# One fused attention and mixture-of-experts block: a reordered beginning, and split F32R products for the later expert slots

## The chip, the cores and the metric

One core of a Trainium2 chip runs one program. The metric is the device time in microseconds (us) of one execution; three runs of the kernel before are shown.

## What is computed

Eight sequences of 256 rows of 256 numbers (`x`, float32) pass through two layers, each with a residual. The first is linear attention with 16 heads of 16 and a decay per head, in chunks of 128 rows; the second sends each row to the one best of 8 experts.

```python
# attention, on n = layernorm(x)
q, k, v = silu(n @ Wq), silu(n @ Wk), silu(n @ Wv)          # 16 heads of 16
D       = exp(ld * (i - j)) for i >= j, else 0              # per head, 128 x 128
o_chunk = (q k^T * D) v + (q S) * exp(ld * (i + 1))         # S: state of the chunk before
S_new   = exp(ld * 128) * S + (k * exp(ld * (127 - i)))^T v
gate    = (n @ Wg1) @ Wg2
x       = x + (rmsnorm_per_head(o * sigmoid(gate)) * norm_w) @ Wo
# experts, on m = layernorm(x)
e, p    = argmax, max over experts of sigmoid(m @ router_w)
x       = x + p * ((silu(m @ gate_w[e]) * (m @ up_w[e])) @ down_w[e])
```

`gate_w` and `up_w` are 256x512 for each expert, `down_w` is 512x256.

## The kernel before

The program is written by hand for each engine: one instruction list each for SyncE (`sp`), GpSimd (`pool`), ScalarE (`act`), VectorE (`dve`) and TensorE (`pe`), in the order of their calls. Engines meet only through named semaphores: `reached(eng, name, n)` waits for a count, and `ready`, `freed` and `landed` do the same for an expert slot.

**Beginning.** Constants and weights are made ready. GpSimd loads `log_decay` to all partitions (`ld_row`, L326) and builds the index tables, the identity and the head masks. ScalarE issues the loads of `w_r`, Wv, Wo, `nw`, `w_g1` and eight copies of Wg2 (L503 to L510), then spreads `ld_row` to `ld_exp` (L587). VectorE writes `decay_log` over `decay`, 128x2048 (L919), ScalarE takes its exponential (L592) and GpSimd cuts it to the causal half (L367). VectorE splits Wq and Wk together into a high part in F32R and the rest (`split_weights`, L732 and L717), and Wg2, Wg1 and Wv after them.

**Pairs.** A pair is one sequence, two chunks of 128 rows (`t` = 0, 1); there are NP = 8. For each, VectorE takes statistics (`ln1_stats`), GpSimd the root (`ln1_root`), ScalarE writes the normalised rows (`ln1_rows`, L516). TensorE turns them (`x_turn`, L1155), and multiplies: `q_proj`, `k_proj`, `v_proj` (three F32R passes each, all under L1144: high x high, high x low, low x high), `g_narrow` and `g_wide`, `scores` (L1232), `state_product`, `pv` (L1256), `head_sums`, `root_turn` (L1281), `attn_out` (L1292). VectorE multiplies scores by the decay (`apply_decay`, L813), gates (`gate`), takes the root per head in eight small steps and `head_root` (L860), and adds the residual (L878). `choose` picks the expert of pair p, `ranks` and `place` give each row its place in `sorted_rows` in memory, and GpSimd writes it there (`sort`). The orders interleave pair n with n - 1 and n + 1.

**Slots.** Sorted rows are worked off in 23 slots of 128 rows, each with one expert. Slots 0 to 4 (EARLY = 5) are known after six pairs (`early_table`), the others after all eight (`counts`, `late_table`). SyncE loads a slot's rows (`load_xs`, L308) once the buffer is free: after `few` (L998, L999) and `xs1` (`x1_out`, L635) of two slots before. TensorE then does `xs_turn` (L1352), `gate2` (L1362), `up2` (L1370), `h_turn` (L1378) and `down` (L1388), all in F32, for gate, up and down with the expert's weights read from SBUF at an offset in a register. ScalarE does `xsT_out` (L623), `h_silu` (L630), `x1_out` and `hT_out` (L640), VectorE `hidden` (L1005), `keep_few` and `combine` (L1012), GpSimd the indirect store (L458). Slots 0 to 5 are written out among the last work of pair 7; from FIRST = 6 on a loop runs two slots a turn. Before slot 5's rows are loaded, `fill_ends` must have written the padding rows (L315 on SyncE, L343 on GpSimd).

TensorE's order per slot in the loop:

```python
expert_pipeline(pe, [(gate2, 0), (h_turn, -1), (up2, 0), (xs_turn, 1), (down, -1)])
```

`weights_of` (L1340) reads the offset into a register; it is called behind the other waits of gate2, up2 and down.

Of the kernel before, what the change touches and what calls it, by code (L numbers as in the profile page):

```python
# [5 lines left out]
ALU = mybir.AluOpType  # L6
# [8 lines left out]
P = 128  # L15
# [19 lines left out]
def lightning_block(nc, x, log_decay, wq, wk, wv, wo, wg1, wg2, norm_w, router_w, gate_w, up_w, down_w, out):  # L35
# [28 lines left out]
    with ExitStack() as ctx:  # L64
# [17 lines left out]
        w_hi = sb("w_hi", [P, KC, 2 * D + VR], F32R)  # L82
        w_lo = sb("w_lo", [P, KC, 2 * D + VR], F32R)
# [20 lines left out]
        ld_row = sb("ld_row", [P, H])  # L104
        ld_exp = sb("ld_exp", [P, D])
# [28 lines left out]
        gT = [sb(f"gT{i}", [P, KC, N]) for i in range(2)]  # L134
# [4 lines left out]
        ogT = [sb(f"ogT{i}", [P, KC, N]) for i in range(2)]  # L139
# [9 lines left out]
        w_g2 = probs[1][:, 0, 0:2, :].rearrange("p c t -> p (c t)")  # L149
# [3 lines left out]
        junk = ld_exp  # L153
# [44 lines left out]
        xsT = [gT[i][:, :, 0:P] for i in range(2)]  # L198
# [3 lines left out]
        yo = [kT[i][:, 0, :] for i in range(2)]  # L202

# [4 lines left out]
        SB = [S[:, 512 * j:512 * j + 512] for j in range(4)]  # L208

# [27 lines left out]
        FIRST = EARLY + 1 + (EARLY + 1) % 2  # L237
        assert (SLOTS - 1) % 2 == 0
# [17 lines left out]
        def _(sp):  # L256
# [68 lines left out]
        def _(pool):  # L325
            pool.dma_start(ld_row[:, :], log_decay.rearrange("(a h) -> a h", a=1).broadcast_to([P, H])).then_inc(sem("ld_in"), 16)  # L326
# [1183 lines left out]
```

## Time and profile before

| | us |
|---|---|
| median of 3 runs | 300.58 |
| lowest, highest | 299.87, 301.35 |
| the profiled execution | 299.08 |
| its span, first to last instruction | 297.4 |

```profile
span 297.4 us, 6461 instructions
PE 264.4 (89%) x1932; PEld 186.2 (63%) x1933; DVE 149.9 (50%) x452; ACT 114.6 (39%) x271; POOL 79.4 (27%) x159
PE   0278999999999999989688989999999999999970
DVE  1885478888888888778535521212211321132120
ACT  0676335454545455431433322233224322432320
```

PE is TensorE's products, PEld its weight loads, DVE VectorE, ACT ScalarE, POOL GpSimd; SPq, ACTq and the like are the queues that issue. The lines of digits are the span in 40 slices, each digit the busy share in tenths. A product's end is modelled, so durations of neighbouring products overlap; differences of starts are safer. An idle time in brackets names what ended it; "issue" is time in which the engine waited for nothing that the profile shows, register reads among it.

### The profile page before, as it was taken

What the parts mean: (1) busy time and instruction counts of PE and PEld (TensorE: products, weight loads), DVE (VectorE), ACT (ScalarE), POOL (GpSimd) and SP (SyncE); (2) the same over time, 40 slices, a digit from 0 to 9 for tenths busy, and PEclk for the clock granted to TensorE, in tenths of its full rate; (3) what the DMA queues carried; (4) which work ended last, traced back from release to release, by engine and by line L of the source; (5) the groups of instructions that cost most, each with busy time, mean ns of one, the idle gap of its engine ahead of it and who ended that gap; (6) DMA issues with size and microseconds to landing.
All of it is one profiled execution on the core that took longest, in us unless ns stands there. A gap on an engine that the chain in (4) does not pass through costs nothing.

```text
span 297.4 us, 6461 instructions
## 1 busy us (share of the span) xinstructions
PE 264.4 (89%) x1932; PEld 186.2 (63%) x1933; DVE 149.9 (50%) x452; ACT 114.6 (39%) x271; POOL 79.4 (27%) x159
## 2 busy tenths in 40 slices
PE   0278999999999999989688989999999999999970
PEld 0177888888787878776354546556655656565540
DVE  1885478888888888778535521212211321132120
ACT  0676335454545455431433322233224322432320
POOL 6216305060616161421107511121121112111211
PEclk9999999999999999999999999999999999999996
DMA  7900600717171770601102521111111020112000
GB/s 173 335 8 3 231 3 5 246 38 248 40 247 39 250 238 13 220 32 40 37 2 91 178 80 39 55 50 26 38 37 42 27 53 25 54 31 55 15 2 0
DMA packets 18968, 24.90 MB, mean 84 GB/s; under 512 B 2895, under 2 KB 13664, under 8 KB 18944
## 3 DMA queue, kind: packets, MB, share of 16 engines
q1 hardware_dynamic: 15184, 18.91, 20.5%
q0 software_dynamic: 2144, 4.99, 5.0%
q10 hardware_dynamic: 1616, 0.68, 0.8%
q8 instruction: 14, 0.23, 0.3%
q14 instruction: 10, 0.08, 0.1%
HBM read 19.05 MB, written 6.45 MB: 86 GB/s over the span
## 4 chain that ended last, share of the span: by engine, by line
PE 71%; issue 9%; DVE 6%; ACT 3%; ACTq 3%; DMA 2%; POOL 2%; SPq 2%; POOLq 0%; DVEq 0%
PE OT L1388 12%; PE S L1362 12%; PE S L1370 11%; PE S L1144 6%; PE S L1232 6%; PE AO L1292 4%; DVE probs L813 3%; PE XT L1144 3%; PE OT L1256 3%; PE S L1378 3%; ACTq L510 2%; PE XT L1270 2%; PE S L1352 2%; PE S L1188 2%; DMA vx<-sorted_rows 2%
## 5 line engine op out<-in xcount | busy, mean ns | idle before, releaser
L1005 DVE SCALAR_TENSOR_TENSOR probs<-S,vx,probs 128x512 f32<-128x512 f32 x23 | 17.3, 751 | 70.2 <-PE S L1370 69.2
L458 POOL DMA_INDIRECT out<-kT,tok_u x23 | 22.7, 988 | 101.9 <-DVE kT L1012 101.3
L1362 PE MATMUL S<-w_exp,gT 128*128 x92 | 44.3, 604 | 3.2 <-issue 2.3
L1388 PE MATMUL OT<-w_exp,qb 128*128 x184 | 44.0, 382 | 2.2 <-issue 2.2
L640 ACT ACTIVATE qb<-S 128x512 f32<-128x512 f32 x23 | 13.7, 597 | 81.1 <-PE S L1378 81.1
L1370 PE MATMUL S<-w_exp,gT 128*128 x92 | 43.4, 594 | 0.0
L813 DVE TENSOR_TENSOR probs<-S,decay 128x1024 f32<-128x1024 f32 x32 | 37.7, 1216 | 4.3 <-PE S L1232 4.3
L1388 PEld LDWEIGHTS OT<-w_exp,qb 128*128 128x128 f32 x184 | 33.2, 190 | 7.8 <-issue 4.2
L452 POOL DMA_INDIRECT sorted_rows<-pay,pos x16 | 16.4, 1025 | 44.8 <-DVE pos L914 41.5
L1362 PEld LDWEIGHTS S<-w_exp,gT 128*128 128x128 f32 x92 | 15.8, 189 | 18.2 <-issue 16.8
L1012 DVE SCALAR_TENSOR_TENSOR kT<-OT,few,xn 128x256 f32<-128x256 f32 x23 | 11.1, 483 | 24.8 <-PE OT L1388 24.8
L1370 PEld LDWEIGHTS S<-w_exp,gT 128*128 128x128 f32 x92 | 15.8, 190 | 11.6 <-issue 11.5
L1256 PE MATMUL OT<-probs,vx 128*32 128x128 f32 x512 | 20.6, 279 | 1.1 <-DVE probs L813 0.7
L1378 PEld LDWEIGHTS S<-ident,probs 128*128 128x128 f32 x92 | 11.5, 141 | 11.7 <-issue 11.6
L1232 PE MATMUL S<-qb,kT 32*128 32x256 f32 x256 | 18.3, 399 | 0.5 <-DVE probs L813 0.5
L568 ACT ACTIVATE sqT<-hroot 128x512 f32<-128x512 f32 x8 | 5.0, 629 | 30.1 <-DVE hroot L860 30.1
L1256 PEld LDWEIGHTS OT<-probs,vx 128*32 128x32 f32 x512 | 12.1, 109 | 7.0 <-DVE probs L813 2.9
L630 ACT ACTIVATE probs<-S,vx 128x512 f32<-128x512 f32 x23 | 15.7, 681 | 0.4 <-PE S L1362 0.4
L1292 PE MATMUL AO<-w_o,onT 128*128 128x265 f32 x64 | 15.7, 388 | 0.0
L1232 PEld LDWEIGHTS S<-qb,kT 32*128 32x128 f32 x256 | 11.9, 184 | 3.6 <-DVE probs L813 2.1
L1352 PEld LDWEIGHTS S<-ident,vx 128*128 128x128 f32 x46 | 6.2, 141 | 12.2 <-issue 9.8
L1378 PE MATMUL S<-ident,probs 128*128 128x128 f32 x92 | 13.8, 273 | 0.0
(207 smaller groups left out, 454.2 us busy)
## 6 DMA issues: line engine op xcount, KB each, us to landing
w_exp<-in_L_ffn_gate_w SPq DMA_DIRECT2D x8, 512.0 KB, 3.7
w_exp<-in_L_ffn_up_w SPq DMA_DIRECT2D x8, 512.0 KB, 5.6
w_exp<-in_L_ffn_down_w SPq DMA_DIRECT2D x8, 512.0 KB, 7.1
vx<-sorted_rows SPq DMA_DIRECT2D x23, 134.0 KB, 2.1
xin<-in_L_attn_x SPq DMA_DIRECT2D x8, 256.0 KB, 2.9
sorted_rows<-pad_row POOLq DMA_DIRECT2D x5, 134.0 KB, 2.9
sorted_rows<-pad_row SPq DMA_DIRECT2D x4, 134.0 KB, 2.3
out<-kT,tok_u POOLq DMA_INDIRECT x23, 2.4
```

The lines of the kernel that those rows point to most:

```text
L452: pool.indirect_dma_start(out=sorted_rows, out_offset=bass.IndirectOffsetOnAxis(ap=pos[p % 2][:, t:t + 1], axis=0), in_=pay[p % 2][:, t, : ...
L458: pool.indirect_dma_start(out=out_rows, out_offset=bass.IndirectOffsetOnAxis(ap=tok_u[s.half][:, 0:1], axis=0), in_=yo[s.half], in_offset= ...
L813: nc.vector.tensor_tensor(probs[t][:, c, :, :].rearrange("p (j a) s -> p j (a s)", a=2), S[:, :].rearrange("p (j x) -> p j x", j=4)[:, :, ...
L1005: nc.vector.scalar_tensor_tensor(out=hh[s.half], in0=SB[1], scalar=xs[s.half][:, ROOT:ROOT + 1], in1=sg[s.half], op0=ALU.mult, op1=ALU.mul ...
L1144: ins = nc.tensor.matmul(dst, lhs, rhs, start=(i == 0), stop=(i == len(pairs) - 1))
L1232: ins = nc.tensor.matmul(SB[j][:, c * 2 * P:(c + 1) * 2 * P], kT[p % 2][r, c, t * P:(t + 1) * P], qb[p % 2][r, :, c, t * P:(t + 1) * P], s ...
L1256: ins = nc.tensor.matmul(OT[32 * j:32 * j + 32, cols], vx[p % 2][:, t, c * QS + j, a, :], probs[t][:, c, 2 * j + a, :], start=(a == 0 and ...
L1292: ins = nc.tensor.matmul(o[:, 0:AW], onT[:, c, t * P:(t + 1) * P], w_o[:, c, :], start=(c == 0), stop=(c == KC - 1))
L1362: ins = nc.tensor.matmul(SB[0], xsT[s.half][:, c, :], w_exp[:, bass.ds(w + c * F, F)], start=(c == 0), stop=(c == KC - 1))
L1370: ins = nc.tensor.matmul(SB[1], xsT[s.half][:, c, :], w_exp[:, bass.ds(w + (KC + c) * F, F)], start=(c == 0), stop=(c == KC - 1))
L1378: ins = nc.tensor.transpose(SB[2][:, c * P:(c + 1) * P], hh[s.half][:, c * P:(c + 1) * P], ident[:])
L1388: ins = nc.tensor.matmul(OT[:, 0:D], hT[s.half][:, c, :], w_exp[:, bass.ds(w + GU + c * D, D)], start=(c == 0), stop=(c == FC - 1))
```

## The change

Constants: GpSimd makes the identity first. `log_decay` comes as one row of 16 (`ld_one`) on ScalarE's queue, and TensorE spreads it to 128 partitions (`spread_ld`) and Wg2 to eight blocks (`spread_wide`), so that one load of Wg2 is left. Loads: Wv goes to SyncE's queue behind Wk, and the loads of x(2) and of the experts wait for Wv. The first rows are normalised on VectorE (`first_rows`); `decay_log`, its exponential and the causal cut go in halves; Wq and Wk are split one after the other; `vx` is zeroed by VectorE. Orders of all engines at the beginning change, with ten short `warm_up` products on TensorE between the first steps. `ogT` and `gT` have one buffer in place of two; pair 0's gate goes to another PSUM bank (`G`).

Pairs and early slots: some orders change (`head_root` ahead of `place`, `q_out` ahead of `spread_roots`, and for pair 7 the root steps ahead of `choose`, `counts` ahead of `h_turn(slot(1))`, `xs_turn(slot(0))` ahead of `head_sums`, `early_counts` ahead of `state_product`, early_table steps 6 to 8 ahead of the last `apply_decay`).

Slots from 6 on (`SPLIT = FIRST`): ScalarE copies the slot's gate and up weights to F32R (`g_high`, `u_high`), VectorE subtracts for the low part (`g_low`, `u_low`) and for the rows (`xs_low`), and TensorE makes each of gate and up from six F32R products. All register reads stand ahead of the waits. Cut to its core:

```diff
+        SPLIT = FIRST
+        def weights_of(eng, value_load, s):
+            if s.known():
+                eng.wait_ge(sem("slot_w"), 1 if s.index() < EARLY else 2)
+            settle(eng)
+            return value_load(slot_w[0:1, bass.ds(s.index(), 1)], min_val=0, max_val=(E - 1) * EW)
...
-            for i in range(P // HD):
-                act.dma_start(w_g2[i * HD:(i + 1) * HD, :], wg2).then_inc(sem("w_g2_in"), 16)
+            act.dma_start(w_g2, wg2).then_inc(sem("w_g2_in"), 16)
...
+            def g_high(s):
+                held["w"] = weights_of(act, nc.scalar.value_load, s)
+                freed(act, "gate2_ps", s, back=1)
+                nc.scalar.activation(wx_hi[:, 0:KC * F], w_exp[:, bass.ds(held["w"], KC * F)], ACT.Copy).then_inc(sem("g_high"), 1)
...
-            expert_pipeline(act, [(hT_out, -1), (h_silu, 0), (x1_out, 0), (xsT_out, 1)])
+            expert_pipeline(act, [(g_high, 1), (hT_out, -1), (h_silu, 0), (xsT_out, 1), (u_high, 1), (x1_out, 0)])
...
+            def first_rows():
+                reached(dve, "ln1_pow", 1)
+                reached(dve, "ln1_mv", 1)
+                for t in range(2):
+                    ins = nc.vector.tensor_scalar(xn[0][:, t, :], xin[0][:, t, :], mv1[0][:, t, 0:1], rs1[0][:, t:t + 1],
+                                                  ALU.subtract, ALU.mult)
+                ins.then_inc(sem("xn_first"), 1)
...
+            def xs_low(s):
+                ready(dve, "xsT", s)
+                freed(dve, "up_ps", s)
+                nc.vector.tensor_tensor(xs_lo[s.half], SB[3][:, 0:D].rearrange("p (c t) -> p c t", c=KC),
+                                        xs_hi[s.half].bitcast(F32), ALU.subtract).then_inc(sem("xs_low"), 1)
+            def g_low(s):
+                held["w"] = weights_of(dve, nc.vector.value_load, s)
+                ready(dve, "g_high", s, extra=-SPLIT)
+                nc.vector.tensor_tensor(wx_lo[:, 0:KC * F], w_exp[:, bass.ds(held["w"], KC * F)],
+                                        wx_hi[:, 0:KC * F].bitcast(F32), ALU.subtract).then_inc(sem("g_low"), 1)
...
-            expert_pipeline(dve, [(hidden, 0), (keep_few, 0), (combine, -1)])
+            expert_pipeline(dve, [(g_low, 1), (xs_low, 1), (hidden, 0), (keep_few, 0), (combine, -1), (u_low, 1)])
...
+            def split_passes(dst, s, cols, low_ready):
+                for c in range(KC):
+                    nc.tensor.matmul(dst, xs_hi[s.half][:, c, :], wx_hi[:, cols(c)], start=(c == 0), stop=False)
+                ready(pe, "xs_low", s, extra=-SPLIT)
+                for c in range(KC):
+                    nc.tensor.matmul(dst, xs_lo[s.half][:, c, :], wx_hi[:, cols(c)], start=False, stop=False)
+                low_ready()
+                for c in range(KC):
+                    ins = nc.tensor.matmul(dst, xs_hi[s.half][:, c, :], wx_lo[:, cols(c)], start=False, stop=(c == KC - 1))
+                return ins
...
             def down(s):
+                w = weights_of(pe, nc.tensor.value_load, s)
                 ready(pe, "hT", s)
                 freed(pe, "yo", s, back=1)
...
-                w = weights_of(s)
```

VectorE's new order at the beginning: `clear_values`, `widen_ld`, `ln1_stats(0)`, `decay_log(0)`, `repeat_blocks`, `decay_log(1)`, `head_constants`, `first_rows`, `split_narrow`, Wq split, Wk split, `x_low(0)`, `split_values`, `ln1_stats(1)`, `centre_output`, `split_wide`, `keys_decayed(0)`, `narrow_low(0)`, `apply_decay(0, 0, 0)`, `x_low(1)`, `apply_decay(0, 0, 1)`. TensorE's: `spread_ld`, `spread_wide`, `x_turn(0)`, `q_proj(0)`, `k_proj(0)`, `v_proj(0)`, `g_narrow(0)`, `k_turn(0)`, `scores(0, 0)`, `x_turn(1)`, `turn_wo`, `g_wide(0)`, `state_product(0)`, `q_proj(1)`, `scores(0, 1)`. ScalarE's: its loads, `k_decays`, `ld_cols`, `exp_table`, `q_decays`, `decay_exp(0)`, `xT_out(0)`, `decay_exp(1)`, `k_out(0)`, `q_out(0)`, `v_out(0)`, `ln1_rows(1)`, `narrow_out(0)`. On GpSimd `ln1_root(1)` stands ahead of the causal cut.

## Rows read from the trace of the kernel before

**Rows 1.** Busy time by stage: window, length, busy us (instructions) of each engine

```profile
core 0: us, PE busy (x) PEld busy (x) DVE busy (x) ACT busy (x) POOL busy (x), PEclk, DMA share, GB/s
0.00:25.76 25.76, 10.01 (x59) 8.64 (x60) 13.73 (x37) 12.68 (x25) 10.99 (x30) 1.00 0.52 149
16.26:19.60 3.34, 3.33 (x16) 3.34 (x16) 3.20 (x14) 2.20 (x4) 0.00 (x0) 1.00 0.00 0
25.76:130.40 104.64, 103.83 (x1217) 86.70 (x1216) 84.51 (x237) 52.13 (x140) 34.84 (x88) 1.00 0.39 132
130.40:185.57 55.17, 48.08 (x274) 29.29 (x275) 27.51 (x109) 16.30 (x39) 14.91 (x22) 1.00 0.21 63
185.57:279.60 94.03, 94.03 (x353) 56.48 (x353) 21.82 (x64) 31.28 (x64) 15.73 (x16) 1.00 0.14 40
```

**Rows 2.** Timeline of TensorE in one slot: start, us, engine, line, operation

```profile
220.84 1.98 PE L1362 MATMUL S<-w_exp,gT 128*128 x4
...
222.66 0.60 PE L1378 MATMUL S<-ident,probs 128*128 128x128 f32 x4
...
223.09 1.88 PE L1370 MATMUL S<-w_exp,gT 128*128 x4
...
224.81 0.38 PE L1352 MATMUL S<-ident,vx 128*128 128x128 f32 x2
...
225.03 1.90 PE L1388 MATMUL OT<-w_exp,qb 128*128 x8
...
226.76 1.88 PE L1362 MATMUL S<-w_exp,gT 128*128 x4
```

**Rows 3.** Chain that ended last: q_proj of a later pair

```profile
56.42 1.41 PE XT L1144 x12
```

**Rows 4.** Groups by line: names, shapes, count | busy us, mean ns

```profile
L717 DVE TENSOR_TENSOR w_lo<-w_exp,w_hi x1: 1225/1225/1225, 11.5 to 11.5; 128x1024 fp32r<-128x1024 f32 x1
...
L592 ACT ACTIVATE decay<-decay 128x2048 f32<-128x2048 f32 x1 | 1.9, 1894 | 0.0
...
L806 DVE TENSOR_TENSOR kd<-AO,k_decay 128x256 f32<-128x256 f32 x8 | 3.4, 424 | 1.8 <-PE AO L1218 1.6
...
L458 POOL DMA_INDIRECT out<-kT,tok_u x23 | 22.7, 988 | 101.9 <-DVE kT L1012 101.3 <-issue 0.6
```

**Rows 5.** A slot's rows: last read, next load, and its time to landing

```profile
219.81 0.15 DVE L999 COPY tok_u<-vx 128x1 uint32<-128x1 uint32 x1
220.25 12.10 SPq L308 DMA_DIRECT2D vx<-sorted_rows  x3
...
vx<-sorted_rows SPq DMA_DIRECT2D x18, 134.0 KB, 2.1
```

**Rows 6.** Chain that ended last, ahead of down(22)

```profile
286.71 1.02 issue
```

**Rows 7.** Timeline and chain of the beginning

```profile
4.58 0.41 DVE L727 BATCH_NORM_AGGREGATE mv<-st 128x2 f32<-128x6 f32 x2
...
9.19 1.28 ACT L587 ACT_TABLE_LOAD   x1 [9.19 <-issue]
...
10.84 0.66 DVE L732 CAST w_hi<-w_exp 128x1024 fp32r<-128x1024 f32 x1
...
13.74 1.11 PE L1155 MATMUL XT<-ident,xn 128*128 128x128 f32 x4 [2.03 <-ACT xn L516]
...
25.83 1.08 PE S L1232 x16
...
38.81 0.44 PE XT L1155 x4
```

**Rows 8.** Timeline of the early slots, with TensorE's idle time in brackets

```profile
144.51 1.98 PE L1362 MATMUL S<-w_exp,gT 128*128 x4 [1.60 <-issue]
...
147.90 0.19 DVE L860 SCALAR_TENSOR_TENSOR hroot<-hsq,hfirst 128x32 f32<-128x32 f32 x1
...
150.36 1.98 PE L1362 MATMUL S<-w_exp,gT 128*128 x4 [0.89 <-ACT gT L623]
...
159.88 1.98 PE L1362 MATMUL S<-w_exp,gT 128*128 x4 [0.75 <-issue]
...
176.92 0.44 PE L1352 MATMUL S<-ident,vx 128*128 128x128 f32 x2 [0.60 <-DMA vx<-sorted_rows]
```

More of the change, by code:

```diff
@@ L138, in lightning_block @@
         probs = [sb(f"probs{i}", [P, KC, HPC, P]) for i in range(2)]
-        ogT = [sb(f"ogT{i}", [P, KC, N]) for i in range(2)]
+        ogT = sb("ogT", [P, KC, N])
         sqT = sb("sqT", [P, KC, N])
@@ L202, in lightning_block @@
         yo = [kT[i][:, 0, :] for i in range(2)]
+        wx_hi, wx_lo = [w[:].rearrange("p c e -> p (c e)")[:, 0:GU] for w in (w_hi, w_lo)]
+        xs_hi, xs_lo = [[b[:, :, i * P:(i + 1) * P] for i in range(2)] for b in (xT, xT_low)]
         XT, OT = ps("XT", 512), ps("OT", 512)
@@ L208, in lightning_block @@
         SB = [S[:, 512 * j:512 * j + 512] for j in range(4)]
+        blocks = probs[1][0:HD, 0, 2, :]
+        ld_long = junk[0:1, :]
+        ld_row, ld_exp, ld_wide = SB[2][:, 0:H], OT[:, 0:H], OT[:, H:H + KC]
+        G = [OT[:, :]] + [SB[1]] * (NP - 1)
         block = ctx.enter_context(nc.Block())
@@ L683, in _ @@
             sum_squares(NP - 2)
+            h_silu(slot(0))
             logits_tanh(NP - 2)
-            h_silu(slot(0))
             spread_roots(NP - 1)
@@ L689, in _ @@
             hT_out(slot(0))
+            h_silu(slot(1))
             sum_squares(NP - 1)
-            h_silu(slot(1))
             x1_out(slot(1))
@@ L1103, in _ @@
             root_step(NP - 1, 5)
-            choose(NP - 2)
-            early_table(11)
             root_step(NP - 1, 6)
@@ L1108, in _ @@
             head_root(NP - 1)
+            choose(NP - 2)
             place(NP - 2)
+            early_table(11)
             normalise(NP - 1)
             hidden(slot(0))
+            keep_few(slot(0))
             residual(NP - 1, 0)
+            early_table(12)
             residual(NP - 1, 1)
-            early_table(12)
-            keep_few(slot(0))
             hidden(slot(1))
@@ L1130, in _ @@
             combine(slot(3))
+            g_low(slot(6))
             hidden(slot(5))
+            xs_low(slot(6))
             keep_few(slot(5))
             combine(slot(4))
-            expert_pipeline(dve, [(hidden, 0), (keep_few, 0), (combine, -1)])
+            u_low(slot(6))
+            expert_pipeline(dve, [(g_low, 1), (xs_low, 1), (hidden, 0), (keep_few, 0), (combine, -1), (u_low, 1)])
         @block.tensor
@@ L1348, in xs_turn @@
                 freed(pe, "xsT", s, back=1)
+                if split(s) and not (s.known() and s.index() == SPLIT):
+                    ready(pe, "xs_low", s.later(-1), extra=-SPLIT)
                 if s.known() and s.index() == 0:
@@ L1355, in gate2 @@
             def gate2(s):
+                w = None if split(s) else weights_of(pe, nc.tensor.value_load, s)
                 ready(pe, "xsT", s)
@@ L1448, in _ @@
             attn_out(NP - 2, 0)
+            xs_turn(slot(0))
+            head_sums(NP - 1)
             attn_out(NP - 2, 1)
-            head_sums(NP - 1)
-            xs_turn(slot(0))
             gate2(slot(0))
@@ L1465, in _ @@
             gate2(slot(2))
+            counts()
             h_turn(slot(1))
-            counts()
             up2(slot(2))
```

367 lines of the change are left out of this document (224 added, 143 removed).

## The prediction

> **What bounds the kernel now.** I read the table by stage first, then the timeline of one slot, then the waits of the two stretches where TensorE is not full. The expert slots are the largest stage that the change touches: from gate2 of slot 6 to gate2 of slot 22, 16 slots, TensorE is busy 94.03 of 94.03 us, VectorE 21.82 and ScalarE 31.28 [rows 1]. So a slot costs 94.03 / 16 = 5.88 us, all TensorE: gate2 1.82, h_turn 0.43, up2 1.72, xs_turn 0.22, down about 1.73 (differences of starts) [rows 2]. Pairs 0 to 7 (25.76 to 130.40) are TensorE's too, 103.83 of 104.64. It is free only in the beginning (10.01 of 25.76) and where routing feeds the first slots (48.08 of 55.17) [rows 1]. Work that leaves TensorE in the slots is time, and so is an earlier start of pair 0.
>
> **Late slots (6 to 22, 17 of them).** Removed: gate2 and up2 in plain F32, where one weight load with 512 columns costs 1.72 / 4 = 0.43 us and each product needs four. Added: six F32R products each (high x high, low x high, high x low, two chunks). The same kind in q_proj is 12 instructions with 256 columns in 1.41 us, 0.1175 each [rows 3]. At one column a cycle of 2.4 GHz 256 columns are 0.107, so 0.011 is fixed and 512 columns cost 0.213 + 0.011 = 0.225; if the whole doubles, 0.235. I take 0.225: 6 x 0.225 = 1.35 for 1.72, twice a slot, 0.74 saved, 17 x 0.74 = 12.6 us (10.5 at 0.235). A slot becomes 5.14.
>
> The Trainium skill, in "TensorE: Matmul & The Clock Gate", Back-to-back issue gap, gives columns / 2.4 GHz plus 2.5 ns for a full-clock start-to-start. That is 109 ns at 256 columns where the row has 117.5, so the trace is 8% above it; by the page 512 columns are an estimated 0.216 and the saving 14.5 us.
>
> What has to stay hidden: ScalarE gains two copies 128x1024 per slot (g_high, u_high). The copy-like activation of 2048 is 1.89 us [rows 4]; half is 0.95 and with a fixed part that doesn't halve some 1.05. ScalarE goes from 31.28 / 16 = 1.96 to 4.06 us. VectorE gains g_low and u_low, each exactly the measured subtraction 128x1024 of 1.225 us, and xs_low, sized like the 128x256 product out of PSUM, 0.42 [rows 4]: 21.82 / 16 = 1.36 becomes 4.23. Both are under 5.14. Since w_hi and w_lo hold one slot's pair, order matters. From the end of gate2(s): g_high to 1.2, g_low to 2.4; behind hT_out and h_silu, xsT_out ends at 2.6, xs_low at 3.0, hidden at 3.7, combine (down ends at 3.9) at 4.4, u_low at 5.5. TensorE wants g_low about 4.2 and u_low 6.4, so 0.9 is to spare. x1_out now stands behind u_high and ends at 3.9; the next xs load starts 0.3 to 0.45 after VectorE's and ScalarE's last read (0.29 after tok_u now) and lands 2.1 later [rows 5], 6.4 to 6.5, against an xs_turn at 6.9. It is hidden by 0.4. ScalarE and VectorE each get one register read a slot. No row of theirs shows one; on TensorE an exposed one is 0.75 to 1.0 us [rows 6, 8]. On ScalarE it falls behind x1_out (ends 3.9) and before 5.25, on VectorE behind u_low (5.5) and before 6.4: hidden for nothing, or 0.1 each. Bounds: 0 to 1.0 a slot on VectorE.
>
> Entering: slot 6 has g_high queued behind h_silu(5), then x1_out, so g_low lands near 4.25 and xs_low, behind hidden(5), near 5.4 after gate2(5). gate2(6) waits for xs_low some 0.9 us: +0.9 (0 to 2).
>
> **Registers read ahead.** In the loop the reads hide behind TensorE's queue and their move is worth nothing. At the end it isn't: down(22) waits for hT, then 1.02 for its register [rows 6]; read ahead, -1.0 (0.8 to 1.0, the range of the exposed ones).
>
> **Routing (pair 7 and slots 0 to 5).** TensorE stood 1.60 us before gate2(0), 0.89 before gate2(1), 0.75 before gate2(2) [rows 8], register reads wholly or mostly. Two orders change as well. choose(6) moves behind the root steps of pair 7, whose last one (head_root, 147.90) had stood behind it [rows 8] and held root_turn back, about 0.5. head_sums and its mean_square no longer stand before residual(6,1) in quite the same way: early_table 6 to 8 go ahead of the last apply_decay (+0.4 on that chain) and gate(7) starts right after normalise (-0.7 there). Adding up: gate2(1) at about 147.6 for 150.36 (-2.7); behind it choose(7) and ranks move alike, gate2(2) drops its 0.75 too (-3.5); counts goes ahead of h_turn(1), four transposes, 0.43 (-3.9). late_table, keep_few(2), the load of slot 4, fill_ends on SP and the load of slot 5 are one chain, so the stall at 176.92 moves with them; its register read stays exposed because down(3) still stands behind xs_turn(5). I take -3.8. Bounds: only the two later reads, -1.6; all five terms, -5.0. Taking counts' chain off early means TensorE's slots 3 to 5 move by the same amount, else the load of slot 5 is late next.
>
> **The beginning.** Removed: eight loads of Wg2 (one is left) and other issues ahead of ScalarE's first instruction, which starts at 9.19; its ld_exp, decay_exp (1.89) and ln1_rows(0) stood ahead of x_turn(0) at 13.74 [rows 4, 7]. Now xn(0) comes from VectorE. Its queue from 4.99 (ln1_stats(0)) [rows 7]: two halves of decay_log 2.4, blocks and parity 0.6, rows 0.6: x_turn(0) near 8.6. Then split_narrow 0.6, Wq and Wk in halves of 0.66 + 1.23 together with their own fixed parts 2.5, x_low 0.7: q_proj(0) starts near 12.3, where VectorE's queue, not TensorE, sets the end. Before, the split pair and x_low released it at 16.26, so -4.0. ScalarE in the meantime has exps, xT_out (10.3), half an exp and the table load, 1.28 [rows 7], over by 12.6. Then k, v, q_out (behind k_out) and v_out: scores(0,0) near 18.4 instead of 25.83. pair 0 itself gets longer: x_turn(1), turn_wo and g_wide(0) (1.1) move behind scores(0,0), and narrow_low, apply_decay, x_low(1) come one after another on VectorE, leaving TensorE waits of about 0.9 and 0.5. So the 12.98 us from scores(0,0) to x_turn(2) (25.83 to 38.81) [rows 7] become about 15.1: x_turn(2) near 33.5, -5.3. Bounds: -2, if ln1_stats(1), POOL's ln1_root(1) ahead of causal, or a late weight load holds VectorE; -7, if those waits vanish. Warm-ups, 20 products 128x128, sit in TensorE's idle time. In the window 16.26 to 19.60 the granted clock reads 1.00, yet 16 products of 256 columns take 0.209 us each [rows 1], the pace of 1.2 GHz; it had risen by the time of q_proj's 0.1175 in the later pairs [rows 3]. If the warm-ups keep it up, q_proj(0) saves 1.3; if not, k and v absorb part of it. I count 0 and keep 1.3 either way within the bounds.
>
> Single ogT and gT: gate(n) waits for square(n-1) and normalise(n-1), g_out(n+1) for gate(n); each is done some microseconds before. spread_roots behind q_out comes 0.3 later, root_turn too, but pv(n,1,0) waits for probs anyway. Pairs: 0 (-0.5 to +2).
>
> **Sum.** -12.6 + 0.9 - 1.0 - 3.8 - 5.3 = -21.8. The profiled execution took 299.08 (span 297.4, 1.68 around it): 277.3. The median shown is 1.5 above that execution, so I say 278.7.
>
> **Rivals.**
> 1. VectorE or ScalarE sets the slot. If each register read is paid in full, VectorE is 4.23 + 1.0 plus gaps, 5.25 to 5.5; at 5.42 each slot gives back 0.28, 4.8 us: 283.5. For: one instruction of slack, and chains that cross engines four times. Against: a quarter of VectorE's time is free. The Trainium skill, "SBUF — State Buffer", 🔬 SBUF: two separate sides, adds a reason: a VectorE op with two SBUF inputs and a GpSimd op that reads SBUF lock each other out. As a mechanism here: g_low or u_low waits for the store, 0.98 busy a slot [rows 4], so VectorE is 4.23 + 0.98 = 5.21, 0.1 to 0.3 above TensorE, 1.7 to 5 us: 280.5 to 283.5. No row of before has the two together, so the trace leaves it open (by that rule alone 0.05 of this rival's chance).
> 2. The beginning gives only 2 us because VectorE's queue grew: 278.7 + 3.3 = 282; with routing at its lower bound, 284.
> 3. Slower: the F32R product with 512 columns runs at the pace of an F32 pass, 0.43. A slot has twelve: 5.16 for 3.44, +1.72, 17 x 1.72 = 29.2 in place of -12.6: 320.5. The kernel is slower than before once a product costs over 0.33 us (9.2 us of other gain, / 34 = 0.27 a gate; 1.99 / 6). Against it: q_proj's 0.1175.
> 4. It doesn't do what it says: reads ahead don't take effect because the sequencer still takes them behind the wait; then tail and routing keep 1.0 and 2.5: 282.
>
> **How the numbers follow.** Forecast 0.58; rival 1 0.19; rival 2 0.13; rival 3 0.02; rival 4 0.05; several small losses at once, within 0.5% or slower, 0.03. The forecast's own range is 274 to 282; the range takes in rivals 1, 2 and 4 and the bounds: 272.5 to 286. A measurement of this kernel can tell about 0.5% from no change. Faster by more 0.96, same 0.01, slower 0.03.
>
> **What would show it.** A gate2 of 1.35 and a slot of 5.14 with TensorE still full: right; TensorE waiting on g_low, xs_low or u_low: rival 1. scores(0,0) near 18.4 and x_turn(2) near 33.5. gate2(2) near 151.1 (159.88 - 5.3 - 3.5). No gap before down(22). A product of 512 columns above 0.25 us or x_turn(2) after 37 would make the prediction wrong.

## The result, and the profile after

The changed kernel takes 287.92 us (median, 287.71 to 288.36) where the kernel before took 300.63 (299.87 to 301.35) beside it: a ratio of 0.958, 95% interval 0.955 to 0.961. The prediction was 278.7 us, its range 272.5 to 286.0, so the gain came, 12.7 us of it, and 9.2 us of what was expected did not. The two profiled executions took 299.08 and 288.36 us, with spans of 297.4 and 286.7 us.

The slots first. Busy time in two stretches of them (window, length, busy us and instructions of each engine), the counterpart of the last line of [rows 1]:

```profile
180.50:269.00 88.50, 84.00 (x411) 68.27 (x409) 64.93 (x113) 59.23 (x96) 17.81 (x16) 1.00 0.15 43
214.00:270.00 56.00, 53.78 (x265) 44.12 (x264) 41.21 (x72) 38.20 (x62) 11.14 (x10) 1.00 0.14 42
```

TensorE, full before, is idle for 4.5 of 88.5 us. VectorE is busy 74% of the second stretch and ScalarE 68%, so neither sets the pace by its sum. The timeline of TensorE shows the split products and where it stands, in brackets:

```profile
213.56 1.99 PE L1531 MATMUL OT<-w_exp,qb 128*128 x8 [0.41 <-issue]
215.20 0.82 PE L1468 MATMUL S<-w_hi,xT 128*128 128x512 f32 x2
215.86 0.62 PE L1471 MATMUL S<-w_hi,xT_low 128*128 128x512 f32 x2
216.32 0.63 PE L1474 MATMUL S<-w_lo,xT 128*128 128x512 f32 x2
216.78 0.60 PE L1521 MATMUL S<-ident,probs 128*128 128x128 f32 x4
...
218.61 0.38 PE L1485 MATMUL S<-ident,vx 128*128 128x128 f32 x2
218.83 1.92 PE L1531 MATMUL OT<-w_exp,qb 128*128 x8
...
224.66 1.99 PE L1531 MATMUL OT<-w_exp,qb 128*128 x8 [0.45 <-issue]
```

Two products of 512 columns follow each other in 0.46 us, 0.23 each, against the 0.225 that the sum used. By differences of starts gate2 took 1.58 us (215.20 to 216.78) and up2 1.47 where 1.35 was said, but h_turn and an unhindered down became shorter (0.36 for 0.43, 1.57 for 1.73); starts shift between neighbours, so the whole slot is the safer measure. Down starts 5.27 us after the one before it, and then 5.83: at every second slot, and twice running at the loop's entry, TensorE stands ahead of it (mostly 0.4 to 0.6 us, in all 0.17 to 0.57), released by nothing that the profile names ("issue"). Over 14 slots (191.32 to 268.96) the mean is 5.55 us, where 5.14 was forecast and [rows 1] give 5.88. The waits of 180 to 272 us (engine, line, what released it: us in total, times, longest) say the same:

```profile
DVE w_lo L1081 <- ACT w_hi L661: 20.8, 17, 4.0
...
PE OT L1531 <- issue: 4.0, 9, 0.6
...
PE S L1471 <- DVE xT_low L1073: 0.5, 1, 0.5
```

TensorE waits once for xs_low (entering the split, 0.5 us where 0.9 was forecast), never for g_low or u_low, and nine times in front of down, L1531.

The beginning, in the chain that ended last (start, us, what), and the rows of the same stretch as [rows 7]:

```profile
5.29 2.01 PE AO L1414 x8
...
9.49 3.41 PE AO L1414 x16
...
17.60 0.89 PE AO L1414 x8
...
19.18 0.89 PE AO L1414 x8
20.07 1.07 PE S L1337 x16
```

scores(0,0) begins at 20.07 for 25.83, x_turn(2) at 34.34 for 38.81. L1414 is the warm-up: ten calls of two products each, and each product shows as two instructions, 40 in all. It stands in the chain four times. The routing stretch, as [rows 8]:

```profile
139.63 1.88 PE L1500 MATMUL S<-w_exp,q 128*128 x4
...
144.14 0.18 PE L1405 MATMUL AO<-mask,upper 128*128 128x16 bf16 x1 [0.91 <-DVE mask L971]
...
145.78 1.98 PE L1500 MATMUL S<-w_exp,kd 128*128 x4 [0.40 <-issue]
...
154.30 0.18 PE L1405 MATMUL AO<-mask,upper 128*128 128x16 bf16 x1 [0.65 <-DVE mask L971]
...
155.30 1.98 PE L1500 MATMUL S<-w_exp,q 128*128 x4 [0.74 <-issue]
...
172.04 0.44 PE L1485 MATMUL S<-ident,vx 128*128 128x128 f32 x2 [0.69 <-DMA vx<-sorted_rows]
173.04 1.99 PE L1531 MATMUL OT<-w_exp,qb 128*128 x8 [0.57 <-issue]
...
277.12 1.99 PE L1531 MATMUL OT<-w_exp,qb 128*128 x8 [0.77 <-ACT qb L682]
```

gate2(0), gate2(1) and gate2(2) come 4.88, 4.58 and 4.58 us earlier, gate2(6) 5.07 (180.50 for 185.57). The last line is down(22): the 1.02 us of [rows 6] is gone, as forecast; what is left there is its wait for ScalarE's hT_out.

So the ledger, profile against profile (spans -10.7 us, forecast -21.8):

| term | forecast | measured | from |
|---|---|---|---|
| beginning, to x_turn(2) | -5.3 | -4.47 | 38.81, 34.34 |
| pairs, to scores(7,0) | 0 | +1.4 | 130.67, 127.60 |
| pair 7 and routing, to gate2(6) | -3.8 | -2.0 | 185.57, 180.50 |
| slots and tail, to down(22) | -12.7 | -5.55 | 287.74, 277.12 |

### The profile page after: what moved, and what is told of

It reads as the page before. It is cut to its first block, busy times and chain, and to the rows that moved or that the text cites. A ratio compares the mean times of both kernels' runs of the same rounds, so it can differ in the third digit from the quotient of the medians.

```text
span 286.7 us, 6926 instructions
## 1 busy us (share of the span) xinstructions
PE 263.1 (92%) x2048; PEld 209.1 (73%) x2049; DVE 199.0 (69%) x513; ACT 144.0 (50%) x304; POOL 79.9 (28%) x157
## 3 DMA queue, kind: packets, MB, share of 16 engines
HBM read 18.93 MB, written 6.45 MB: 88 GB/s over the span
## 4 chain that ended last, share of the span: by engine, by line
PE 75%; issue 8%; DVE 8%; ACT 2%; SPq 2%; DMA 1%; POOL 1%; DVEq 0%; ACTq 0%; POOLq 0%
PE OT L1531 13%; PE S L1241 8%; PE S L1337 6%; PE S L1471 6%; PE S L1474 5%; PE S L1468 5%; PE AO L1398 5%; PE XT L1241 4%; PE OT L1362 4%; DVE probs L880 3%; PE S L1521 3%; PE XT L1376 3%; PE AO L1414 3%; PE S L1500 2%; PE S L1290 2%
## 5 line engine op out<-in xcount | busy, mean ns | idle before, releaser
L478 POOL DMA_INDIRECT out<-kT,tok_u x23 | 24.9, 1083 | 94.3 <-DVE kT L1100 93.7
L1531 PE MATMUL OT<-w_exp,qb 128*128 x184 | 44.7, 386 | 5.4 <-issue 4.6
L1531 PEld LDWEIGHTS OT<-w_exp,qb 128*128 128x128 f32 x184 | 33.2, 190 | 12.1 <-issue 8.4
L1081 DVE TENSOR_TENSOR w_lo<-w_exp,w_hi 128x1024 fp32r<-128x1024 f32 x17 | 20.8, 1225 | 20.8 <-ACT w_hi L661 20.8
L661 ACT ACTIVATE w_hi<-w_exp 128x1024 fp32r x17 | 18.0, 1059 | 29.3 <-PE S L1474 29.3
L1468 PE MATMUL S<-w_hi,xT 128*128 128x512 f32 x68 | 26.1, 464 | 0.0
L682 ACT ACTIVATE qb<-S 128x512 f32<-128x512 f32 x23 | 13.5, 586 | 22.9 <-PE S L1521 22.9
L1471 PE MATMUL S<-w_hi,xT_low 128*128 128x512 f32 x68 | 21.4, 396 | 0.5 <-DVE xT_low L1073 0.5
L1474 PE MATMUL S<-w_lo,xT 128*128 128x512 f32 x68 | 21.2, 393 | 0.0
L1086 DVE TENSOR_TENSOR w_lo<-w_exp,w_hi 128x1024 fp32r<-128x1024 f32 x17 | 20.6, 1214 | 0.0
L551 ACT ACTIVATE qb<-XT,parity 128x512 f32<-128x512 f32 x16 | 10.1, 684 | 19.5 <-PE XT L1241 19.5
L1100 DVE SCALAR_TENSOR_TENSOR kT<-OT,few,xn 128x256 f32<-128x256 f32 x23 | 11.1, 483 | 12.4 <-PE OT L1531 11.9
L447 POOL TENSOR_TENSOR qd<-q,q_decay 128x256 f32<-128x256 f32 x8 | 5.9, 732 | 47.1 <-ACT q L552 47.0
L665 ACT ACTIVATE w_hi<-w_exp 128x1024 fp32r x17 | 18.0, 1056 | 0.0
```

Of the source, the lines that this page charges most:

```text
L478: pool.indirect_dma_start(out=out_rows, out_offset=bass.IndirectOffsetOnAxis(ap=tok_u[s.half][:, 0:1], axis=0), in_=yo[s.half], in_offset= ...
L1081: nc.vector.tensor_tensor(wx_lo[:, 0:KC * F], w_exp[:, bass.ds(held["w"], KC * F)], wx_hi[:, 0:KC * F].bitcast(F32), ALU.subtract).then_in ...
L1086: nc.vector.tensor_tensor(wx_lo[:, KC * F:GU], w_exp[:, bass.ds(held["w"] + KC * F, KC * F)], wx_hi[:, KC * F:GU].bitcast(F32), ALU.subtra ...
L1468: nc.tensor.matmul(dst, xs_hi[s.half][:, c, :], wx_hi[:, cols(c)], start=(c == 0), stop=False)
L1471: nc.tensor.matmul(dst, xs_lo[s.half][:, c, :], wx_hi[:, cols(c)], start=False, stop=False)
L1474: ins = nc.tensor.matmul(dst, xs_hi[s.half][:, c, :], wx_lo[:, cols(c)], start=False, stop=(c == KC - 1))
```

## The experiments

The theory to test (A): down's register read (`weights_of`) stands in TensorE's queue behind xs_turn, whose first instruction waits for the landing of the next rows. The read begins only then; what is left of TensorE's work is the end of up2, from the landing on, and one pair of transposes, 0.22 us, and the read is longer. The starts in the trace of after fit: load at 209.98 us, landing 2.1 later at 212.1, xs_turn at 212.77, down at 213.56 where it was due at 212.99. That is 1.5 behind the landing. Rivals: (B) the loop's branch or the fetch of its second half, since every second slot is hit; (C) VectorE or ScalarE.

All medians below stand beside runs of the kernel before with medians of 300.5 to 301.1, as with the changed kernel itself. e9 to e11 ran on another chip than e1 to e8. Single runs of the kernel before spread from 298.75 to 302.50 us, so differences of 1 us or so between two variants (e2, e3, e8) can't be told from times alone; there the traces carry the reading.

| kernel | us, median (range) | ratio to before, 95% |
|---|---|---|
| changed kernel | 287.92 (287.71 to 288.36) | 0.955 to 0.961 |
| e1_read_first | 284.08 (283.90 to 284.18) | 0.942 to 0.951 |
| e2_few_first | 287.58 (286.75 to 288.74) | 0.954 to 0.965 |
| e3_no_warmups | 287.28 (286.70 to 287.91) | 0.953 to 0.963 |
| e4_no_split | 291.91 (291.77 to 293.11) | 0.968 to 0.977 |
| e5_read_before_xs_turn | 282.05 (281.91 to 282.32) | 0.931 to 0.943 |
| e6_read_before_h_turn | 281.75 (281.57 to 281.98) | 0.930 to 0.942 |
| e7_routing_reads | 285.22 (284.19 to 286.08) | 0.940 to 0.953 |
| e8_pair_orders | 286.82 (286.30 to 287.33) | 0.947 to 0.959 |
| e9_short_warmups | 286.01 (283.88 to 287.54) | 0.948 to 0.956 |
| e10_all_edits | 277.81 (277.34 to 278.23) | 0.920 to 0.926 |
| e11_sums_later | 288.32 (286.15 to 289.90) | 0.952 to 0.963 |

### Down's read, first of the slot

```diff
+            def read_down(s):
+                early["w"] = weights_of(pe, nc.tensor.value_load, s)
...
-            expert_pipeline(pe, [(gate2, 0), (h_turn, -1), (up2, 0), (xs_turn, 1), (down, -1)])
+            expert_pipeline(pe, [(read_down, -1), (gate2, 0), (h_turn, -1), (up2, 0), (xs_turn, 1), (down, -1)])
```

(`down` then takes its offset from `early["w"]`; so too in e5, e6 and e10.)

> The changed kernel with one edit: in the loop over the slots the register read of down's offset stands ahead of gate2, where every wait before it in TensorE's queue has long passed, instead of behind xs_turn's wait for the landing of the next rows. Theory A (in every second slot the read starts only when the rows have landed, and down waits for it): the idle 0.41 to 0.57 us ahead of every second down goes, with the slow restart of 0.24 us behind it; the slots come down from 5.55 to 5.21 to 5.25 us, 15 x 0.3 = 4.5 to 5 us in all, 283.1 us. Theory B (the loop's branch or the fetching of instructions at its second half holds TensorE): the stall stays as it is, 287.9 us. Theory C (VectorE's subtraction u_low, or its whole row of work, sets the slot): the stall moves ahead of up2 or stays, 287.5 to 287.9 us.

284.08 us, 3.8 less; 4.8 were expected. No wait ahead of down is left in the loop. But the slots are 5.20 and 5.48 us by turns (216.86, 222.06, 227.54), and the rest has moved: ahead of the first product of the loop's first slot the weight load (PEld) now stands 0.41 us.

```profile
222.06 1.91 PE L1536 MATMUL OT<-w_exp,qb 128*128 x8
223.99 0.73 PE L1468 MATMUL S<-w_hi,xT 128*128 128x512 f32 x2
...
223.98 0.30 PEld L1468 LDWEIGHTS S<-w_hi,xT 128*128 128x128 f32 x2 [0.41 <-issue]
```

This down is the last of the loop's body: behind it come the branch and, in this kernel, the read. So A holds for the stall ahead of down, C falls, and B may be left with a small part of its own.

### The rows' buffer freed sooner

```diff
-            expert_pipeline(dve, [(g_low, 1), (xs_low, 1), (hidden, 0), (keep_few, 0), (combine, -1), (u_low, 1)])
+            expert_pipeline(dve, [(g_low, 1), (hidden, 0), (keep_few, 0), (xs_low, 1), (combine, -1), (u_low, 1)])
```

> The changed kernel with one edit on VectorE: in the loop over the slots hidden and keep_few stand ahead of xs_low, so that the buffer of rows comes free, and the next rows' load starts, 0.4 us or more earlier; the read stays where it is. Theory A: the landing comes 0.4 to 0.7 us earlier in every slot, so most of the stall of 0.41 to 0.57 us ahead of every second down goes: 7 x 0.4 to 0.7 = 3 to 5 us, 283 to 285 us. Theory B (branch or fetch): no change, 287.9. Theory C (VectorE's own work sets the slot): no change, since the sum of its work is the same, or a loss of up to 0.4 us per slot where xs_low is then late for gate2's second pass: 288 to 294 us.

287.58 us: no change that can be told. This was a miss of what A led to expect (283 to 285 us), and its timeline says why.

```profile
208.01 0.15 DVE L1068 COPY tok_u<-vx 128x1 uint32<-128x1 uint32 x1
208.17 0.51 ACT L677 ACTIVATE xn<-vx 128x256 f32<-128x256 f32 x1
208.90 0.34 SPq L330 DMA_DIRECT2D vx<-sorted_rows  x1
```

tok_u ends at 208.16, but the load starts at 208.90, 0.22 us behind ScalarE's x1_out, which reads the same buffer. It starts 2.19 us after the down before it (206.71); in the changed kernel it was 2.20 (207.78 to 209.98). There tok_u ended at 209.67 and x1_out at 209.75: the load waits for both, and they end within 0.1 us of each other, so moving one gains nothing. "No change" is also what B and C led to expect, so the experiment doesn't tell between them and A.

### Down's read one place earlier, and in the middle of the slot

```diff
+            expert_pipeline(pe, [(gate2, 0), (h_turn, -1), (up2, 0), (read_down, -1), (xs_turn, 1), (down, -1)])
```

> The changed kernel with one edit: down's register read moves by one place only, from behind xs_turn's wait for the landing to ahead of it (gate2, h_turn, up2, read, xs_turn, down). With the read ahead of gate2, right behind the loop's branch, the stall ahead of down was gone, but in every second slot the first product of gate2 came 0.35 us late, behind the branch. Theory A (the landing's wait ahead of the read is the whole stall) and the read beside the branch the whole of the new gap: both are gone, every slot takes 5.21 us, last down at 272.9 less 7 x 0.28 = 270.9, 282.1 us. Rival (the gap of 0.35 us belongs to the branch alone, wherever the read stands): slots of 5.21 and 5.49 us as with the read first, 284.1 us. Rival (a read costs TensorE's queue its time whatever stands ahead of it): a stall of some tenths ahead of down or xs_turn in every slot, 285 to 288 us.

```diff
+            expert_pipeline(pe, [(gate2, 0), (read_down, -1), (h_turn, -1), (up2, 0), (xs_turn, 1), (down, -1)])
```

> The changed kernel with down's register read between gate2 and h_turn: two thirds of a slot away from the landing's wait, and behind gate2's own waits for g_low and xs_low instead. Theory A: no stall ahead of down, slots of 5.21 us, 282.1 us, where the waits inside gate2 pass 1 us or more before its last product ends; they pass when xs_low and g_low end, some 0.5 us into gate2, so 0.9 us of products is left to cover a read of 0.75 to 1.4 us: a gap of 0 to 0.5 us ahead of h_turn would show the same rule at another wait (282 to 288 us). Rival (branch alone): 5.21 and 5.49 us, 284.1 us.

282.05 us where A said 282.1, and 281.75. The read has moved past one single instruction group in the first of them, xs_turn with its wait, and 5.9 us are gone. The slots are even (down starts of the first, then the busy time of its slots):

```profile
210.94 1.91 PE L1536 MATMUL OT<-w_exp,qb 128*128 x8
216.14 1.91 PE L1536 MATMUL OT<-w_exp,qb 128*128 x8
...
184.90:263.00 78.10, 78.10 (x393) 65.36 (x391) 60.47 (x106) 56.31 (x91) 16.70 (x15) 1.00 0.15 46
```

5.20 us each, TensorE full again. The branch is the same in both, and it costs nothing where it stands alone: B has no part left, and the gap in the first experiment came with the read next to the branch. The distance to the landing fits that gap too. In e1 the load starts at 219.05, so it lands at about 221.15; gate2, due 1.57 behind down at 223.63, begins at 223.99, and branch and read stand between. In e4 below gate2's own read stands behind the same branch, but the landing (210.39 + 2.1) comes 4.2 us ahead of gate2 (216.71), and no gap shows. This reading is argued from the rows. The feared gap ahead of h_turn didn't show. That only every second slot was hit follows from the loads: behind an unhindered down the next load starts 2.20 us after it (207.78 to 209.98), behind a late one 1.71 after it (213.56 to 215.27), since what frees the buffer had not been late. The load then lands in time, the slot isn't hit, and the next one is. This reading of the alternation is argued from the rows; the place of the read is shown.

### The split taken out alone

```diff
-            return not s.known() or s.index() >= SPLIT
+            return False
...
-            expert_pipeline(dve, [(g_low, 1), (xs_low, 1), (hidden, 0), (keep_few, 0), (combine, -1), (u_low, 1)])
+            expert_pipeline(dve, [(hidden, 0), (keep_few, 0), (combine, -1)])
```

(g_high and u_high go from ScalarE's list likewise, and all five from slot 6.)

> The changed kernel with the split of gate and up taken out alone: all slots compute gate2 and up2 in float32 as in the kernel before, and the reads keep their new places. It measures what the split is worth. The slots go back from 5.55 us to the 5.92 us of the kernel before, where TensorE was busy without a gap: 15 x 0.37 = 5.6 us less 0.9 us for entering the split, 292.6 us. If the stall ahead of every second down has its cause in the place of the read (theory A), it can show here too only where the slot leaves no more than 1 us behind the landing: the longer up2 covers it, and the slots stay at 5.92. If the stall comes from the loop itself (theory B), every second slot shows it and the slots come out at 6.1 to 6.2 us: 295 to 297 us.

291.91 us. From 197.52 on every slot is 5.82 us (197.52, 203.34, 209.16), without a stall, with the same loop and the same place of the read: the longer slot covers it. So the split is worth 4.0 us as the changed kernel has it, and 9.9 with the read out of its way (291.91 to 282.05); 11.7 had been forecast. In the loop TensorE's list differs from that of the kernel before only in where the three reads stand, ahead of the waits of their own steps, so the 5.82 against the 5.88 of [rows 1] is put down to them: 0.06 a slot or 1 us in all, where the prediction had counted nothing.

### The early slots' reads

```diff
             up2(slot(0))
+            read_early(slot(1))
             ranks(NP - 2)
...
             down(slot(0))
+            read_early(slot(2))
             xs_turn(slot(2))
...
+            read_early(slot(3))
             xs_turn(slot(5))
...
+            read_early(slot(4))
             xs_turn(slot(6))
```

> The changed kernel with four register reads of the early slots moved ahead of waits that stand before them in TensorE's queue: gate2(1)'s ahead of ranks(6)'s wait for the mask, gate2(2)'s ahead of the landing's wait of xs_turn(2) and ranks(7)'s mask, and those of down(3) and down(4) ahead of xs_turn(5) and xs_turn(6). Theory A: the issue gaps of 0.40 us ahead of gate2(1), 0.74 us ahead of gate2(2), and 0.57 us ahead of down(3) go, 1.1 to 1.9 us in all (part of it is taken by the waits for the rows behind them: xs_turn(5) waits 0.69 us for its landing either way), 286.0 to 286.8 us. This is the part of the routing stretch that the prediction counted as saved (3.8 us) and that did not come (2.0 came). Rival (the gaps belong to the first fetching of code there): unchanged, 287.9 us.

285.22 us, 2.7 less; 1.1 to 1.9 were expected.

```profile
145.07 1.98 PE L1509 MATMUL S<-w_exp,kd 128*128 x4
...
153.59 0.18 PE L1405 MATMUL AO<-mask,upper 128*128 128x16 bf16 x1 [0.65 <-DVE mask L971]
...
153.80 1.98 PE L1509 MATMUL S<-w_exp,q 128*128 x4
...
170.46 1.92 PE L1540 MATMUL OT<-w_exp,qb 128*128 x8
```

gate2(2) starts 0.21 us behind ranks(7), where it was 1.00 (154.30 to 155.30); down(3) comes 2.58 earlier. The wait for the landing of slot 5's rows, 0.69, was expected to stay and shrank to some 0.2: counts, from which that load's place is worked out, comes 1.50 us earlier (157.21 to 155.71), xs_turn(5) 1.85 (172.04 to 170.19). The other 0.35 of xs_turn(5)'s 1.85 was not traced.

### Two orders put back

```diff
                 scores(n, 0)
-                state_product(n)
                 if n - 2 >= 0:
                     ranks(n - 2)
+                state_product(n)
                 q_proj(n + 1)
...
-            scores(NP - 1, 1)
             pv(NP - 1, 0, 0)
+            scores(NP - 1, 1)
```

> The changed kernel with two orders on TensorE put back as in the kernel before: ranks(n-2) ahead of state_product(n) in the loop over the pairs, and pv(7,0,0) ahead of scores(7,1). Theory D (these orders cost what the trace shows: 0.10 us per pair between state_product and q_proj, and 0.5 us in the last pair, where TensorE stands idle for 1.76 us at 131.27 waiting for the decayed scores): the pair's period comes down from 15.43 to 15.33 us and pv(7,1,1) comes 0.5 us earlier on top, 0.6 to 1.1 us in all, 286.8 to 287.3 us. Rival (the period is set by VectorE's or ScalarE's chain around the single buffer that head_sums waits for): period unchanged at 15.43, 287.4 to 287.9 us.

286.82 us, 1.1 less. The trace shows the gain in the pairs: attn_out(n) starts every 15.36 us (59.09, 74.44, 89.81) instead of 15.43 (59.07, 74.50, 89.95); before it was 15.18 (63.11, 78.29, 93.47). So ranks explains 0.07 of the 0.25 us that each pair had grown. Some 0.1 lies ahead of and in head_sums, and k_proj, g_wide with v_proj, and q_proj take 0.02 to 0.03 longer each; why is open.

### The warm-ups

```diff
-            warm_up(0)
...
-            warm_up(9)
```

> The changed kernel without its 20 warm-up products of the identity at the beginning. Theory W (they stand in TensorE's way: x_low(0) was done at 11.19, q_proj(0) began at 12.55 behind 3.41 us of them, and 0.89 us twice ahead of g_narrow(0) and scores(0,0)): q_proj(0) begins at 11.3 and the beginning gains 1.3 to 3 us, 285 to 286.6 us. Theory K (they raise the granted clock): the products of q_proj(0) and k_proj(0) stay at 0.40 to 0.59 us each for longer and what is gained is given back: 288 to 291 us, with a granted clock lower in the first 25 us than in the changed kernel.

287.28 us, and beside the kernel before the same ratio as the changed kernel (0.958): no change that can be told. The trace shows both theories at work: q_proj(0) starts at 11.29 for 12.55, but its pairs of products stay 0.43 us apart until 14.4 (the pace of 1.2 GHz), where with warm-ups they are 0.24 apart from 13.55 on. x_turn(2) starts at 33.46, 0.88 us earlier than in the changed kernel.

```profile
11.29 0.79 PE L1241 MATMUL XT<-xT,w_hi 128*128 128x256 f32 x2 [2.07 <-DVE xT_low L865]
...
14.44 0.53 PE L1241 MATMUL S<-xT,w_lo 128*128 128x256 f32 x2
14.81 0.41 PE L1241 MATMUL S<-xT_low,w_hi 128*128 128x256 f32 x2
```

```diff
-            warm_up(4)
...
-            warm_up(9)
```

> The changed kernel with 8 warm-up products of the identity kept (those up to x_turn(0) and the first 8 behind it, which by their length of 0.213 us each end at 11.2, when x_low(0) is done) and the other 12 taken out. Theory W (only what stands in TensorE's way costs): q_proj(0) begins at 11.3 instead of 12.55 and finds the higher clock from about 13.3 on as before, scores(0,0) begins when ScalarE's decayed rows are there, 18.2 to 18.9 instead of 20.07: 0.9 to 1.5 us, 286.4 to 287.0 us. Theory K (the clock needs all of them): the products of q_proj(0) stay at 0.21 us each instead of 0.12 until 14.8 as without any warm-up, 287.3 us. Rival (the loop over the pairs waits for another chain in the first pair anyway): 287.9 us.

(Eight products are kept, four ahead of x_turn(0) and four behind it.) 286.01 us, 1.9 less, with a range of 3.7 us where the changed kernel has 0.6. In its profiled execution, the shortest (283.88), the products were already 0.23 apart from 11.65 on:

```profile
11.23 0.58 PE L1241 MATMUL XT<-xT,w_hi 128*128 128x256 f32 x2
11.65 0.39 PE L1241 MATMUL XT<-xT,w_lo 128*128 128x256 f32 x2
```

In the kernel with all edits, which begins with the same instructions, they were 0.43 apart until 13.5. The moment of the rise differs by 2 us between executions of one beginning. x_turn(2) starts at 32.92 there, 1.4 us before the changed kernel's 34.34, and at 31.91 here: of the 2.4 us of this execution 1.0 is the early rise, which is luck.

### All edits together, and one more order

The diffs of e6, e7, e8 and e9 in one kernel.

> The changed kernel with all edits together that gained alone: down's read between gate2 and h_turn in the loop (6.2 us alone), the reads of the early slots ahead of the waits (2.7 us alone), the two orders on TensorE put back (1.1 us alone), and 8 warm-up products instead of 20 (0.6 to 1.2 us expected). If the four stand in different stretches of one chain, their gains add: 287.9 - 6.2 - 2.7 - 1.1 - 0.9 = 277.0 us. If part of them is the same time counted twice (the read of down(3) and the first slots of the loop, or a pair loop that waits for VectorE), 277.5 to 279 us.

277.81 us, a ratio of 0.923 to the kernel before and 10.1 us below the changed kernel: the fastest version of this study. The gains of the four medians add up to 11.9 us, so 1.8 did not come; the result lies in the range that was said for time counted twice (277.5 to 279), and which of it was isn't traced. What is left on TensorE from 120 us on is data:

```profile
PE AO L1405 <- DVE mask L971: 1.9, 3, 0.9
PE OT L1362 <- DVE probs L880: 1.4, 2, 0.7
PE S L1471 <- DVE xT_low L1073: 0.5, 1, 0.5
...
```

On top of it:

```diff
-                head_sums(n)
                 k_proj(n + 1)
+                head_sums(n)
                 g_wide(n + 1)
```

> The kernel with all edits, with head_sums(n) behind k_proj(n+1) instead of ahead of it in the loop over the pairs. In the changed kernel TensorE stood before head_sums for some 0.1 us in each pair, since gate and its square come 0.1 us later than in the kernel before. Theory: the wait is covered, 0.1 us x 6 = 0.6 us less than with all edits, 276.4 us. Rival (the chain head_sums, root, normalise, residual on VectorE sets the next pair, so a sum 1.4 us later is lost again): TensorE waits for root_turn's rows or the decayed scores instead, up to 1 us per pair more, 277 to 283 us.

288.32 us, 10.5 more than with all edits, for one group moved 1.6 us later. The theory fell. The rival had the direction, but its range ended at 283, and it named other waits: on VectorE narrow_low stands behind the first root steps, which need head_sums, and g_wide waits for narrow_low.

```profile
96.32 0.96 PE L1376 MATMUL XT<-head_mean,sqT 128*128 128x16 f32 x8
98.46 0.56 PE L1299 MATMUL S<-narrow,g_pairs 128*128 128x256 f32 x2 [1.17 <-DVE narrow L761]
98.82 0.64 PE L1241 MATMUL S<-w_hi,xT 128*128 128x264 f32 x2
```

The wait is 1.17 us, but behind it the pairs of products of v_proj run 0.44 us apart instead of 0.25, and x_turn is slow too, until 102.2. In the pair before, the same wait of 1.17 us (ahead of 81.94) is followed by pairs 0.24 us apart. A pair costs 16.5 us where only the wait is added and 18.0 where the clock falls too, instead of 15.3. In this execution there are six such waits, 7.0 us, and the clock falls behind two of them, 3.0: together 10.0 of the 10.5.

## Why the prediction was right and wrong

**The slots: the step that failed.** "In the loop the reads hide behind TensorE's queue and their move is worth nothing." It held in a kernel whose slot was 0.6 us longer, and it holds in e4; but it takes all of TensorE's queue for cover, where only the work that is left when the last wait ahead of the read ends is. The same text found that the next rows land at 6.4 to 6.5 against an xs_turn at 6.9, "hidden by 0.4". With a read of 0.75 to 1.0 [rows 6, 8] behind that landing, the sum was at hand: 6.45 + 1.0 against a down at 7.1, late by some 0.3. The two statements were never put together. The landing and xs_turn came as they were said; the read cost more than those rows show, since the held-up down starts 1.5 us behind the landing. The price is 5.9 us (e5), 6.2 (e6), two thirds of the 9.2. The remainder of the slots' shortfall is the size of a slot: 5.20 us instead of 5.14, 1.0 us over 17 slots. Two misses stand behind it. Against e4's 5.82 the split saves 0.62 a slot, not 0.74; the product, 0.23 for 0.225, explains 0.06 of that and the other 0.06 is open. And the moved reads gave back 0.06 that was put at nothing.

**Rival 1** did not happen. In the loop each store begins some 0.26 us before the end of u_low (L1086: 210.14 to 211.35, the store from 211.10) and none runs beside g_low (L1081). u_low took 1.21 us and g_low 1.225 in every slot, so VectorE paid nothing. GpSimd's store grew from a mean of 0.99 us [rows 4] to 1.08, in the loop to 1.11; the three beside no subtraction (one ahead of the loop, two behind it) took 0.98 (instruction, count: ns least, median, most):

```profile
L1081 DVE TENSOR_TENSOR w_lo<-w_exp,w_hi x17: 1224/1225/1226, 179.5 to 267.7; 128x1024 fp32r<-128x1024 f32 x17
L1086 DVE TENSOR_TENSOR w_lo<-w_exp,w_hi x17: 1212/1215/1217, 182.2 to 271.4; 128x1024 fp32r<-128x1024 f32 x17
...
L478 POOL DMA_INDIRECT out<-kT,tok_u x23: 983/1112/1117, 156.3 to 280.5; - x23
```

The Trainium skill, "SBUF — State Buffer", section "SBUF: two separate sides", says that a VectorE operation with two SBUF inputs and a GpSimd operation that reads SBUF lock each other out, and that the one that starts first keeps the ports. The trace agrees in this much: u_low starts first, and only the store is longer, by 0.13 us off the path; that the lock is the cause isn't shown. The sizes of the copies (ScalarE 1.06, VectorE 1.225 and 0.42) came as forecast. Rival 3 did not happen either (0.23 us a product, not 0.43), nor rival 2 (the beginning gave 4.47, not 2).

**Rival 4** was near the truth and put wrongly. The reads did move ahead of their own waits. What holds them is the wait of a step before them in the queue. It accounts for the stall in the loop and for a part of what is missing in the routing.

**Routing.** -2.0 instead of -3.8. The step "gate2(2) drops its 0.75 too" failed: its read stands behind ranks(7)'s wait for the mask, and 0.74 stayed. Likewise gate2(1) kept 0.40 behind ranks(6) and xs_turn(1). e7 gave them back, with more behind them. The stretch ahead of them fell short too: gate2(1) was said at -2.7 and came at -1.5 (4.58 earlier, less the 3.07 of the two terms before). The 1.60 ahead of gate2(0) went, but TensorE then stood 0.91 ahead of ranks(6), where it hadn't waited before: the mask needs ScalarE's sigmoids of pair 6, for which VectorE itself waited until 142.87. That is 15.3 us behind scores(7,0), against 15.5 before, so a part of what the reads gave up became a wait for data. That xs_turn(5) waits anyway and moves along was right.

**The beginning.** q_proj(0) at 12.55 (12.3 said), but for another reason: x_low(0) was done at 11.2, and the warm-ups, said to sit in idle time, held TensorE. x_turn(2) came at 34.34 against 33.5, and at 33.46 without warm-ups (e3).

**The pairs.** 0 was said with +2 as the bound; +1.4 came. The order of ranks and state_product was not costed, though the diff shows it; it is 0.07 of the 0.25 us a pair (e8), and most of the rest is open. Nor was pv(7,0,0) behind scores(7,1), which belongs to the stage after: TensorE stood 1.76 us there for the decayed scores, where it had stood 0.66 and 0.46 before.

## What to carry to other kernels

Here a register read on TensorE was hidden only by the work that was left when the last wait before it in the queue ended, not by all that the queue held; look for the nearest earlier wait that ends late, above all one for a DMA, and put the read ahead of it. Where a change makes a loop's body shorter, go once through all that the old length had covered, with each cover compared with what hangs behind it. An order that moves one group later has to be followed on every other engine to what stands behind its consumer.

## What the runs showed of the hardware

A register read on TensorE behind a wait for a DMA's landing showed as an idle stretch: down started 1.5 us behind the landing (212.1 to 213.56). With the read right behind the loop's branch a turn cost 0.28 us more (e1); the same read behind gate2 or behind up2 cost nothing, the branch alone neither (e5, e6), and in e4 gate2's read behind the same branch, 4.2 us from the landing, neither.

GpSimd's indirect store took 1.11 us where it began under the end of a VectorE subtraction with both inputs in SBUF, and 0.98 elsewhere.

The clock. In the last kernel TensorE waited 1.17 us once per pair. Behind some of these waits, not all, its products took 0.22 us instead of 0.12 (1.2 GHz for 2.4) for 3.8 us, which made 18.0 us of a pair of 16.5; the granted clock from 44 to 120 us was 0.96 where the others have 1.00. In the beginning the rise came between 11.6 and 14.8 us, by what TensorE had done before and by the execution, while the windows of the profile read 1.00 throughout: there the spacing of equal products shows the level, and the column doesn't.
